# Local attention: the queries' norms as the scale of the exponentials

## What was changed

The queries are no longer multiplied by their inverse norms. Since a score's row belongs to one query, the inverse norm goes into the exponentials as a scale for each partition, and the negated maximum, which is their bias, is multiplied by it. The inverse norms `rqk` are kept for four tiles. TensorE's transposes of the queries wait for the rotation's sum alone. The mask still stands in PSUM before the scale.

```diff
-        rqk = sb("rqk", [P, 2, H2], at=la)
+        rqk = sb("rqk", [P, 4, 2, H2], at=la)
...
+        negmax = sb("negmax", [P, 2, PAIRS], at=la)
...
-                        for k, done in ((0, q_scaled), (1, k_scaled)):
-                            to = qkr[:, k, :].rearrange("p (h c) -> p h c", h=H2)
-                            pool.tensor_tensor(to, to, rqk[:, k, :].unsqueeze(2).broadcast_to([P, H2, DH]), ALU.mult)\
-                                .then_inc(done, 1)
+                        to = qkr[:, 1, :].rearrange("p (h c) -> p h c", h=H2)
+                        pool.tensor_tensor(to, to, rqk[:, r % 4, 1, :].unsqueeze(2).broadcast_to([P, H2, DH]), ALU.mult)\
+                            .then_inc(k_scaled, 1)
...
-                    def exps(k, s):
+                    def exps(k, s, of):
                         for c in range(PAIRS):
+                            h = 2 * c + k
                             act.activation(pbuf[:, s, k, c, :], PS[:, 3 + k, c * P:(c + 1) * P], ACT.Exp,
-                                           bias=nb[:, s, k, c:c + 1],
+                                           bias=nb[:, s, k, c:c + 1], scale=rqk[:, of, 0, h:h + 1],
                                            accum_out=rsum[:, s, k, c:c + 1]).then_inc(wexp_done, 1)
...
-                        pe.wait_ge(q_scaled, j + 1)
+                        pe.wait_ge(qk_summed, j + 1)
...
-                        dve.tensor_reduce(nb[:, w, k, :], PS[:, 3 + k, :].rearrange("p (c t) -> p c t", c=PAIRS),
-                                          AX.X, ALU.max, negate=True).then_inc(max_ready, 1)
+                        ch.link(dve.tensor_reduce(negmax[:, k, :], PS[:, 3 + k, :].rearrange("p (c t) -> p c t", c=PAIRS),
+                                                  AX.X, ALU.max, negate=True))
+                        dve.tensor_tensor(nb[:, w, k, :], negmax[:, k, :], rqk[:, (r - 1) % 4, 0, k:H2:2], ALU.mult)\
+                            .then_inc(max_ready, 1)
```

More of the change, by code:

```diff
@@ L348, in network_kernel @@
             sems("late_filled hs_ready qp_done kp_done vp_done sq_ready ssq_ready parts_ready")
-        (qk_summed, q_scaled, k_scaled, qkT_done, qkT_kept, v_kept, sc_done, max_ready, wexp_done) = \
-            sems("qk_summed q_scaled k_scaled qkT_done qkT_kept v_kept sc_done max_ready wexp_done")
+        (qk_summed, k_scaled, qkT_done, qkT_kept, v_kept, sc_done, max_ready, wexp_done) = \
+            sems("qk_summed k_scaled qkT_done qkT_kept v_kept sc_done max_ready wexp_done")
         (pn_ready, pT_done, pT_kept, pv_done, oTs_ready, wo_done, xw_ready) = \
@@ L838, in step @@
                         ch.link(pool.tensor_scalar(rin[:], ssq[:, u, :, :], 1e-24, None, ALU.max))
-                        ch.link(pool.tensor_tensor(rqk[:].rearrange("p a h -> p (a h)"),
+                        ch.link(pool.tensor_tensor(rqk[:, r % 4, :, :].rearrange("p a h -> p (a h)"),
                                                    rin[:].rearrange("p a h -> p (a h)"),
@@ L1093, in step @@
                         act.wait_ge(max_ready, 2 * m + 2)
-                        exps(0, u)
+                        exps(0, u, (r - 2) % 4)
                     if scores:
@@ L1115, in step @@
                         wait(act, pT_done, j - 1)
-                        exps(1, 1 - u)
+                        exps(1, 1 - u, w)
                     if output:
@@ L1911, in step @@
                         maxima(0)
-                tile_steps(dve, step, ch, 2)
+                tile_steps(dve, step, ch, 4)
                 dve.wait_ge(xw_ready, (l + 1) * NT)
```

## What the kernel has to compute

```python
def l2norm(t):
    return t / jnp.clip(jnp.linalg.norm(t, axis=-1, keepdims=True), 1e-12)
...
q = l2norm(q) * qs
k = l2norm(k) * ksc
q, k = rotary_xpos(q, k)
...
bq = q.reshape(b, h, w, WINDOW, d) * QK_SCALE
sim = jnp.einsum('bhwid,bhwjd->bhwij', bq, bk)
mask = (i < j) | (i > j + WINDOW) | (j == -1)
sim = jnp.where(mask, -jnp.finfo(sim.dtype).max, sim)
attn = jax.nn.softmax(sim, axis=-1)
out = jnp.einsum('bhwij,bhwjd->bhwid', attn, bv)
```

## Where the time went without the edit

| | |
|---|---|
| time, median of 3 runs | 2155.07 us (2152.52 to 2156.75) |
| the profiled execution's own time | 2155.71 us |
| its span in the profile | 2153.8 us |
| PE (TensorE matmul) busy | 1789.0 us (83%) |
| PEld (TensorE weight load) busy | 935.0 us (43%) |
| DVE (VectorE) busy | 1536.0 us (71%) |
| ACT (ScalarE) busy | 1276.9 us (59%) |
| POOL (GpSimd) busy | 886.6 us (41%) |
| in the stretch 1450 to 1550 us: PE, DVE, ACT, POOL busy | 90.60, 84.77, 72.27, 89.45 us of 100 |

### Its profile

The page is one execution under the profiler, slowest core; times in us unless marked ns, Lnnn a source line. Parts: engine busy times, 40 slices in busy tenths (PEclk is TensorE's granted clock), DMA queues, the critical chain, the costliest instruction groups (busy, mean ns, idle before and its releaser), DMA issues.

```text
span 2153.8 us, 43142 instructions
## 1 busy us (share of the span) xinstructions
PE 1789.0 (83%) x13296; PEld 935.0 (43%) x13296; DVE 1536.0 (71%) x2914; ACT 1276.9 (59%) x3168; POOL 886.6 (41%) x863
## 2 busy tenths in 40 slices
PE   5899999999999986099947848998979689899793
PEld 2122222222222225088825525666656356666562
DVE  3888788887889934155556578888846388888566
ACT  2577787787788873055534327777743477777431
POOL 3422000000000006745533258898931289988312
PEclk8899999999999996599969959999989799999897
DMA  4344323222233122122120031111100011111000
GB/s 111 92 108 85 58 63 67 50 50 53 63 68 60 27 77 84 50 63 60 55 61 20 1 98 31 29 26 28 30 11 0 5 31 26 28 29 30 11 0 39
DMA packets 106423, 101.24 MB, mean 47 GB/s; under 512 B 19040, under 2 KB 79584, under 8 KB 105760
## 3 DMA queue, kind: packets, MB, share of 16 engines
q1 hardware_dynamic: 101920, 90.37, 18.4%
q0 software_dynamic: 4352, 8.95, 1.2%
HBM read 43.10 MB, written 39.26 MB: 38 GB/s over the span
## 4 chain that ended last, share of the span: by engine, by line
PE 50%; POOL 15%; DVE 13%; issue 10%; ACT 8%; DMA 2%; SPq 1%; DVEq 0%; POOLq 0%; ACTq 0%
PE PS L1218 10%; PE PS L1231 10%; PE PS L1192 6%; POOL rqk L839 4%; POOL qkr L845 4%; PE PS L1354 4%; DVE mx L1571 3%; PE PS L1533 3%; POOL xbuf L780 3%; PE PS L1362 3%; POOL qkr L851 2%; ACT pbuf L1082 2%; PE PS L1541 2%; PE PS L1468 2%; PE PS L1482 2%
## 5 line engine op out<-in xcount | busy, mean ns | idle before, releaser
L1571 DVE TENSOR_REDUCE mx<-PS 128x2 f32<-128x1024 f32 x512 | 603.2, 1221 | 115.8 <-PE PS L1192 113.7
L900 ACT ACTIVATE probs<-PS 128x512 f32<-128x512 f32 x1024 | 550.5, 597 | 171.1 <-PE PS L1218 166.2
L1218 PE MATMUL PS<-qst,kst 75*128 75x512 bf16 (+1 forms) x1024 | 317.6, 391 | 19.0 <-issue 11.7
L1231 PE MATMUL PS<-probs,vaug 128*32 128x512 f32 x2048 | 277.1, 613 | 0.1
L711 POOL CAST mparts<-mneg 128x16 bf16<-128x16 f32 x32 | 6.3, 196 | 648.8 <-DVE mneg L1575 648.8
L1082 ACT ACTIVATE pbuf<-PS,nb 128x128 f32<-128x128 f32 x512 | 183.6, 389 | 66.6 <-DVE nb L1882 66.6
L839 POOL TENSOR_TENSOR rqk<-rin,neghalf 128x16 f32<-128x16 f32 x64 | 209.0, 3266 | 5.3
L1445 PE MATMUL PS<-wl,hs 128*128 128x512 f32 x384 | 187.8, 626 | 8.4 <-DVE prod L1870 4.2
L1192 PE MATMUL PS<-kst,qst 64*128 64x512 bf16 x1024 | 167.9, 395 | 25.5 <-DMA kst<-parts_dram 10.3
L1218 PEld LDWEIGHTS PS<-qst,kst 75*128 75x128 bf16 (+1 forms) x1024 | 66.9, 99 | 267.1 <-ACT probs L900 225.4
L851 POOL TENSOR_TENSOR qkr<-qkr,rqk 128x512 f32<-128x512 f32 x128 | 156.6, 1244 | 11.4 <-POOL qkr L845 11.4
(11 more groups left out here) (245 smaller groups left out, 3279.0 us busy)
## 6 DMA issues: line engine op xcount, KB each, us to landing
xbuf<-zeros SPq DMA_DIRECT2D x32, 645.0 KB, 7.4
veven<-vodd SPq DMA_DIRECT2D x129, 128.0 KB, 2.3
qst<-parts_dram SPq DMA_DIRECT2D x288, 32.0 KB
kst<-parts_dram SPq DMA_DIRECT2D x288, 32.0 KB
xt<-xbuf SPq DMA_DIRECT2D x72, 64.5 KB, 1.9
parts_dram<-parts SPq DMA_DIRECT2D x6, 768.0 KB, 4.6
wpk<-in_moe_w SPq DMA_DIRECT2D x16, 256.0 KB, 4.7
yg<-ybuf SPq DMA_DIRECT2D x16, 256.0 KB, 3.2
```

Of the source, the lines that this page charges most:

```text
L900: act.activation(probs[:, s % 2, h, :], PS[:, score_bank(u, s, h), :], ACT.Exp).then_inc(exp_done, 1)
L1218: pe.matmul(PS[:, score_bank(u, s, h), :], kst[rows, u, h, kt * P:(kt + 1) * P], qst[rows, u, h, 512 * half:512 * half + 512], start=True, ...
L1231: mm = pe.matmul(PS[32 * h:32 * h + 32, VALUES, :], vaug[:, u, kt, h, :], probs[:, s % 2, h, :], start=(kt == 0), stop=(kt == TB - 1))
L1571: dve.tensor_reduce(mx[:, half, k % 2, h:h + 2, k % 8 // 2], PS[:, bank:bank + 2, :], AX.X, ALU.max, negate=True).then_inc(ring_used, 1)
```

## A guess before measuring

A two-tile ring over GpSimd was taken to bound the kernel at 9.3 us a tile, a shorter ring then at 9.05; 0.25 us over some 56 tiles gives 14 us, less two or three: 2142.5 us, range 2129 to 2154.

## Measured

The edit cost 4.8% of the run time.

| | before | after |
|---|---|---|
| time, median | 2155.91 us (2152.52 to 2162.59, 4 runs) | 2261.66 us (2259.68 to 2262.09, 4 runs) |
| ratio | | 1.0485, 95% interval 1.0459 to 1.0511 |
| span in the profile | 2153.8 us | 2260.0 us |
| POOL busy | 886.6 us | 772.9 us |
| DVE busy | 1536.0 us | 1583.2 us |

A forecast was written before the change was run, and what follows sets the result against it.

The forecast's parts named there:

- a ring over GpSimd, two tiles long: Local attention: dependences through GpSimd's squares to exponentials set 9.3 us a tile; removing one multiply would allow 8.8 us.
- a one-tile ring without GpSimd: Local attention: eviction of turned queries and keys, scores, maxima, exponentials, back to eviction; about 8.8 us, 9.05 with the multiply.
- slack of 0.49 us: Eviction of turned queries and keys waiting for TensorE's transposes: 7.3 us over 15 waits, subtracted from 9.3 us.
- "0.22 us" for the new multiply: VectorE's 128x4 multiply behind each maximum: 0.22 us, by the step from the small reciprocal to the next multiply.
- The sentence on the other side: Small multiplies stretched during GpSimd's sum, or longer exponentials: 0.6 us, short ring 9.4 us, about 2161 us; slower 0.08.
- a scale for each partition costs nothing in the likeliest case: Local attention's exponentials: forecast sum holds no cost for their scale; longer exponentials appear only as a possibility for the slower side.

## Review

### Why the prediction was wrong

The forecast was 2142.5 us, with slower by over 0.2% at a chance of 0.08; the kernel took 2261.66 us, 4.85% more than before. **The main cause is that the new 128x4 multiply of two SBUF operands on VectorE can't run while GpSimd's 2.35 us sum runs, and that this hold lies on the path that sets the pace.** With the multiply in and the exponentials' scale out the kernel took 2229.37 us, with both out 2125.98 us: 103.4 us. With the scale in, the multiply costs 98.8 us, and an instruction of one SBUF input in its place 19.6 us, so some 79 us of it are the hold. The longer exponentials come second, 36.85 us when added alone, and the removed GpSimd multiply gives back 29.9 us.

- **That a ring over GpSimd, two tiles long, set the pace and would give back half a microsecond a tile when one multiply left it: right in kind, too large in size.** In the trace of before, GpSimd has some 40% of the chain that ended last (1400 to 1540 us). With the multiply and the scale both left out it has none, and a tile took 8.93 us in place of 9.3, 0.37 us less.
- **That a one-tile ring without GpSimd, through the eviction of the turned queries and keys, the scores and the maxima, stands close behind at 8.8 us: near in size, and partly by luck.** Its slack of 0.49 us was the mean of the 15 waits in the stretch, but the stretch has some 20 tiles; 7.3 us over all of them is 0.36 us, and the ring 8.94 us. And with both additions left out, from 1400 to 1540 us the chain that ended last went by that ring in 4 tiles only. In 11 it went through the addition to the layer's output, the weights times the values and the next projection instead.
- **The step that failed: "0.22 us" for the new multiply.** The price was read off a reciprocal of 128x4, which has one SBUF input. The multiply has two. Between GpSimd's instructions it takes 0.16 us, during the sum it takes as long as the sum still runs, up to 1.59 us; 43 of 128 were held so, 40 of them by the sum. With an instruction of one SBUF input in its place, which copied the maxima, and a constant scale, the time was 2182.40 us; 80 of the 128 copies began inside the sum, and all 128 took 0.16 us. The copy was a reduction, so the kind of instruction changed along with the inputs, and no run parts the two. With the sum split into two instructions the multiply got through between them, 0.45 us, and the whole change took 2196.08 us. The Trainium skill, "SBUF — State Buffer", section "Who interferes with whom", states that a VectorE instruction with two SBUF inputs contends with a GpSimd instruction that reads SBUF, and that the later one blocks until the first is done. The trace agrees for GpSimd's sum and its multiply, with the ends 0.02 us apart, and so does the copy that was not held. It differs for GpSimd's power over 128x16: a division issued while it ran took its usual 0.69 us, so there the measurement decides.
- **The sentence on the other side had the right row and the wrong reading of it.** It took a 128x512 multiply of 1.28 us on VectorE in the trace of before (others of its line take 0.69 us) for one stretched by GpSimd's work. It let 0.22 us become 0.6 us, and came to 2161 us. But that multiply reads two SBUF operands too, and its row fits a hold: GpSimd's first multiply here, issued at 1472.09, takes 1.04 us when nothing is in its way, so it would end at 1473.13, and VectorE's ended at 1473.68, after 0.55 us more. In that trace 45 of VectorE's 128 multiplies of this size took over 0.8 us; each of these began while one of GpSimd's ran, and ended 0.55 us behind it. A hold doesn't grow with the size of what is held, but with what is left of the other engine's instruction; for 128x4 elements it was up to 1.4 us over their own 0.16. GpSimd's two multiplies of that tile, from its timeline (start, length):

```profile
1472.09 2.49 POOL L851 TENSOR_TENSOR qkr<-qkr,rqk 128x512 f32<-128x512 f32 x2 [0.18 <-POOL qkr L845]
```

- **The hold also made a ring that the forecast did not have.** The sum ends the multiply, the multiply releases the exponentials, and through the squares, the other exponentials, the division and the products they release the next sum: 11.04 us a tile, between 11.03 and 11.06 in nine tiles of ten. From the start of the sum to the release of the exponentials it is 2.37 us (1501.81 to 1504.18). With the instruction of one SBUF input it was 1.01 us (1471.19 to 1472.20), and three tiles of four took 9.67 us: 1.36 us less in this piece, 1.37 us less in the tile. A kernel can't be summed only over its semaphores when two engines exclude one another. TensorE's granted clock fell with it, 0.93 in the stretch from 1450 to 1550 us against 1.00 before, and some of its groups took 1.96 us in place of 1.1 us. Around the three slow groups from 1420 to 1515 us the tiles' spacing stayed at 11.04 us, so that wasn't the cause.
- **That a scale for each partition costs nothing in the likeliest case: wrong.** An exponential of 128x128 took 476 ns, and 376 ns with an immediate scale; in the timeline they follow one another at 0.44 us in place of 0.35. With the scale alone, all eight of a tile lie on the ring that sets the pace, 8 x 0.09, or 0.72 us; the tile took 9.54 us against 8.93, 0.61 us more, since with the scale out another ring was the longest. The Trainium skill, "ScalarE: Activation LUTs", section "What ACT_TABLE_LOAD costs", gives about 93 ns for each per-partition pointer operand of an activation; the trace has 100 ns. That alone would have turned the forecast gain into a loss: with the scale and without the multiply the kernel took 2162.83 us, ratio to before 1.0034 [1.002, 1.0047].

### What to carry to other kernels

Before an instruction is moved to VectorE, count its SBUF inputs and look at what GpSimd does at that moment: with two inputs its price is up to the rest of GpSimd's running instruction, whatever its own size (so with the sum and the multiply here, not with the power), and a price must be read from a row with the same kinds of operands. Where a large GpSimd instruction can't be moved away, shorter ones bound the hold. And an extra per-partition operand on many small activations is a fixed cost each: here eight times 0.09 us a tile took back more than the removed 1.24 us of GpSimd gave.

### What the runs showed of the hardware that was not expected

The exclusion works both ways. In the trace of before, 59 of GpSimd's 128 multiplies began while a division of VectorE (128x512, two SBUF inputs) was under way, held ones counted, and took 1.27 to 1.58 us; of the other 69 all but one took 1.04 us.

GpSimd's power over 128x16, whose inputs are both in SBUF, took 3266 ns on average before and 2925 ns after. In the trace of before, 56 of the 64 powers were issued during a division and took 3.19 to 3.34 us. The other 8 ran beside the rotation's products, which have one input in PSUM and one in SBUF, and took 2.92 us. One of the 56, issued 0.14 us into the division:

```profile
1475.26 0.69 DVE L1891 TENSOR_TENSOR pbuf<-pbuf,rrec 128x512 f32<-128x512 f32 x1
...
1475.40 3.33 POOL L839 TENSOR_TENSOR rqk<-rin,neghalf 128x16 f32<-128x16 f32 x1
```

In the trace of after it starts ahead of the division, by 0.22 us, and takes 2.92 us:

```profile
1509.34 2.93 POOL L840 TENSOR_TENSOR rqk<-rin,neghalf 128x16 f32<-128x16 f32 x1
```

```profile
1509.56 0.69 DVE L1896 TENSOR_TENSOR pbuf<-pbuf,rrec 128x512 f32<-128x512 f32 x1
```

The division, though issued second, was not held there: it took its 0.69 us beside the power, as in all 60 tiles of that trace where it began during one. So the power doesn't keep VectorE out for its whole length, as the sum does. Why it doesn't, no run here tells.
